# Attention scores one unit ahead on TensorE, and two additions into x one unit earlier on VectorE

**Profiler page.** How to read it: one execution, slowest core, us unless ns; L and a number is a source line. 1 busy time by engine, 2 the same in 40 slices (tenths; PEclk the granted TensorE clock), 3 DMA queues, 4 the chain that set the end, 5 groups by cost and what they waited for, 6 DMA issues and landing times.

```text
span 717.3 us, 13912 instructions
## 1 busy us (share of the span) xinstructions
PE 557.5 (78%) x5668; PEld 403.4 (56%) x5668; DVE 405.2 (56%) x597; ACT 370.4 (52%) x791; POOL 147.3 (21%) x115
## 2 busy tenths in 40 slices
PE   0187868577967686668999999998639999999980
PEld 0044546454545571345564556666528999997560
DVE  5889998868899367883755545453461121111223
ACT  6986887457786615754557555644321222222212
POOL 1000000000000125841009555520010322322210
PEclk9995687785597999988999999998758999999996
DMA  9500000000000100000000000000049999889825
GB/s 354 163 1 1 1 1 1 1 0 1 1 1 1 30 1 1 0 1 1 1 3 2 2 3 2 3 2 2 31 164 383 422 419 379 307 329 339 309 124 190
DMA packets 18479, 71.38 MB, mean 100 GB/s; under 512 B 4848, under 2 KB 9968, under 8 KB 14704
## 3 DMA queue, kind: packets, MB, share of 16 engines
q1 hardware_dynamic: 15408, 64.20, 23.6%
q0 software_dynamic: 1920, 5.25, 2.0%
q10 hardware_dynamic: 1088, 1.05, 0.4%
HBM read 65.77 MB, written 4.72 MB: 98 GB/s over the span
## 4 chain that ended last, share of the span: by engine, by line
PE 56%; DVE 26%; ACT 10%; issue 4%; DMA 2%; POOL 1%; SPq 0%; ACTq 0%; DVEq 0%; POOLq 0%
PE PS L1416 41%; DVE nmx L1017 3%; DVE arena L930 3%; DVE arena L927 3%; PE PS L1891 2%; PE PS L1454 2%; PE PS L1960 2%; ACT arena L604 1%; PE PS L1667 1%; DVE A L949 1%; PE PS L1532 1%; ACT arena L764 1%; DVE arena L1121 1%; PE PS L1492 1%; DMA arena<-ypair 1%
## 5 line engine op out<-in xcount | busy, mean ns | idle before, releaser
L1416 PE MATMUL PS<-arena 128*128 128x128 f32 (+6 forms) x1376 | 162.1, 296 | 17.1 <-DVE arena L1121 10.1
L1416 PEld LDWEIGHTS PS<-arena 128*128 128x128 f32 (+4 forms) x1376 | 129.3, 167 | 43.0 <-issue 26.1
L604 ACT ACTIVATE arena<-PS,nmx 128x128 f32<-128x128 f32 (+1 forms) x128 | 52.1, 424 | 44.8 <-DVE nmx L1017 44.8
L1469 PE MATMUL PS<-ident,arena 128*128 128x128 f32 x192 | 37.6, 350 | 32.6 <-ACT arena L591 30.5
L1364 DVE TENSOR_TENSOR R<-arena,PS 128x128 f32<-128x128 f32 x16 | 4.6, 288 | 89.3 <-ACT arena L858 89.2
L1469 PEld LDWEIGHTS PS<-ident,arena 128*128 128x128 f32 x192 | 29.1, 181 | 40.4 <-ACT arena L604 25.7
L383 POOL TENSOR_SCALAR arena<-ident,gcol 128x128 f32<-128x128 f32 x4 | 2.4, 601 | 234.0 <-DMA gcol<-in_gcol 234.0
L443 POOL TENSOR_TENSOR arena<-arena 128x1024 f32<-128x1024 f32 x16 | 37.8, 2367 | 41.1 <-DVE arena L1203 33.1
L475 POOL DMA_INDIRECT ypair<-arena,oid x20 | 19.8, 988 | 122.5 <-ACT arena L864 122.5
L1416 PE MATMUL PS<-arena,R 128*128 128x256 f32 x192 | 44.2, 380 | 0.6 <-ACT arena L864 0.6
L1416 PEld LDWEIGHTS PS<-arena,R 128*128 128x128 f32 x192 | 35.2, 190 | 5.1 <-issue 1.0
(11 more groups left out here) (299 smaller groups left out, 1202.9 us busy)
## 6 DMA issues: line engine op xcount, KB each, us to landing
arena<-in_moe SPq DMA_DIRECT2D x23, 1408.0 KB, 6.6
arena<-in_moe SPq DMA_DIRECT2D x23, 768.0 KB
inproj<-in_inproj SPq DMA_DIRECT2D x1, 1344.0 KB, 10.5
arena<-in_fT SPq DMA_DIRECT2D x1, 1024.0 KB, 4.9
xT<-in_xT SPq DMA_DIRECT2D x1, 1024.0 KB, 5.4
R<-in_w1T SPq DMA_DIRECT2D x1, 1024.0 KB, 7.4
R<-in_w2T SPq DMA_DIRECT2D x1, 1024.0 KB, 9.4
R<-in_w3T SPq DMA_DIRECT2D x1, 1024.0 KB, 11.5
```

The source lines that it names most:

```text
L604: sc.activation(pr[u % 2][:, j, 0:n], PS[:, 2 * (u % 2) + j // 2, (j % 2) * 256:(j % 2) * 256 + n], ACT.Exp, bias=nmx[:, u % 2, j:j + 1], ...
L1416: last = mm(dst, l, r, start=(n == 0), stop=(n == len(pairs) - 1))
L1469: last = nc.tensor.transpose(PSB[:, 4 * HALF + c:4 * HALF + c + P], pr[u % 2][:, j, k * P:(k + 1) * P], ident[:])
```

**Starting point.**

| what | value |
|---|---|
| the profiled execution: time, span in the trace | 719.14 us, 717.3 us |
| busy: TensorE, VectorE, ScalarE, GpSimd | 557.5, 405.2, 370.4, 147.3 us |
| mean granted TensorE clock | 0.875 |
| attention stage in the trace | about 48 to 250 us |
| chain that ended last, whole span: TensorE, VectorE, ScalarE | 56%, 26%, 10% |

**Computes.**

```python
x = x + attn(cond(x, f, f, w, u, cond_512), Wq, Wk, Wv, Wo)
# attn, B=4, T=256, D=256, 16 heads of 16:
q, k, v = heads(x @ Wq.T), heads(x @ Wk.T), heads(x @ Wv.T)
att = einsum('bhtd,bhsd->bhts', q, k) / sqrt(16) + causal_mask
z = einsum('bhts,bhsd->bhtd', softmax(att), v)
return merge(z) @ Wo.T
x = x + ffn(cond2(x, ...))
...
```

**Patch.** TensorE issues the scores of unit u + 1 where it issued those of unit u, with the first unit's scores ahead of the loop. VectorE adds the attention output of the first and second four units of each half at the end of units 7 and 11 of that half, and no longer after the maxima of units 8 and 12. Nothing else differs.

```diff
@@ VectorE
-                    if w % 4 == 0 and w >= 8:
-                        add_attention(u // 4 - 2)
                     if u + 4 * c < 7 * FRAME:
                         gate_part(u + 4 * c)
+                    if w in (7, 11):
+                        add_attention((u - 7) // 4)
@@ TensorE
+                scores(16 * c)
                 for w in range(18):
                     u = 16 * c + w
-                    if w < 16:
-                        scores(u)
+                    if w + 1 < 16:
+                        scores(u + 1)
                     if 1 <= w < 17:
                         turn(u - 1)
                     if w >= 2:
```

**Predicted.** The prediction bounded the gain by VectorE's 10.4 us of waits for scores in the attention stage. Its terms, -6 - 1 + 1 = -6 us, took 719.65 us to about 713.5 us, range 705 to 721.

**Outcome.** The edit hardly moved the run time (-0.43%).

The changed kernel took 716.72 us (median of 20 executions, 714.16 to 719.08) against 720.1 us before, measured beside it. The ratio is 0.9957, 95% interval 0.9942 to 0.9971: 3.1 us of 719.65 us less, clear of noise and far inside 2%. One of the 20 executions of the kernel before took 817.45 us and is left out of the ratio. The profiled execution took 718.28 us with a span of 716.5 us, so it lies above its own median and shows less of the gain than the medians do.

A forecast was written before the change was run, and what follows sets the result against it.

The forecast's parts named there:

- VectorE sets the pace: Attention stage: VectorE waits 10.4 us for scores, the most to be regained; ScalarE's 44.8 us of waiting for maxima stay.
- The first failed step: Units 6, 20 and 22 in front: waits for scores go, about 10.4 - 2 x 2.2 = 6 us gained.
- At units 12 and 28: About 2.2 us wait for scores goes, but the earlier addition waits for the projection: nothing gained or up to 1 us lost.
- The second failed step: Additions now in front of units 8 and 24: the prediction named no wait there and booked no term.
- 1 us won because TensorE's values wait less for the addition: Earlier addition frees TensorE's values, which waited 9.7 us for it; no more than 1 us gained, being beside VectorE's work.
- 1 us lost in turned blocks and reciprocals: Turning, values and reciprocal rows come 1.4 us or more later; some reaches VectorE in wide units: 1 us lost.
- The strongest way to the other side: ScalarE's copies before its exponentials cost 1 us in each of 16 wide units: about 729 us; slower by over 2% 0.03.

The follow-up runs named there:

- second pair of profiles: Kernel before and changed kernel each run and profiled once more, nothing else changed: 718.55 us before, 716.42 us changed (10 executions each).

**Why the prediction was wrong.**

I forecast 713.5 us, 6 us less than before, in a range of 705 to 721 us. The time was 716.72 us and the gain 3.1 us: right in direction and in the range, but half the size.

**The main cause of the measured outcome**: issuing the scores one unit ahead takes 7.0 us of waiting for scores from VectorE (10.4 to 3.4 us), and the addition into x, moved ahead of the next unit's maximum, puts 5.0 us of waiting for the output projection back (3.3 to 8.3 us); waits for reciprocals add 1.2 us. In a second pair of profiles it is 8.7 us less, 3.7 us more and 1.2 us more. The proof is the kernel with the scores ahead and the additions left after the maxima of units 8 and 12: 711.26 us, 8 us below the kernel before and some 5 us below the whole change, with the wait for scores at the same 3.4 us and that of the addition at 3.0 us. 1.8 us of what its trace gains over the whole change lie at a copy of the keys behind a projection that ran at the higher clock, and not at the additions.

The forecast of 6 us was a sum. Here it stands beside what VectorE's waits in the attention stage show, in us gained:

| term | forecast | first pair of profiles | second pair |
|---|---|---|---|
| waits for scores, at other units than 8, 12, 24, 28 | 6 | 3.8 | 3.8 |
| units 12 and 28, scores less addition | 0 | 1.4 | 1.5 |
| units 8 and 24, scores less addition | not in the sum | -2.8 | 0.0 |
| values wait less for the addition | 1 | nothing seen | nothing seen |
| reciprocals later | -1 | -1.2 | -1.2 |
| other waits, at the ends of the halves | not in the sum | -0.3 | -0.3 |
| sum | 6 | 0.9 | 3.8 |

From its first maximum to its end the stage was 0.9 us shorter in the first pair and 3.8 us in the second; the 3.1 us of the many executions lie between.

- *VectorE sets the pace, and its 10.4 us of waits for scores bound the gain, not the 44.8 us for which ScalarE waits on the maxima.* Right that VectorE sets the pace: ScalarE still waits 39.4 us for maxima, and from the first maximum to the end of the stage, less VectorE's waits, it is 170.1 to 170.4 us in eight profiles of six programs, with waits between 23.2 and 32.7 us. But 3.4 of the 10.4 us were not there to be gained, as the next step shows.
- *The first failed step: the places other than units 12 and 28 lose their waits for scores, about 10.4 - 2 x 2.2 = 6 us.* They lost 3.8 us, in both pairs of profiles. The first units of the two halves wait 1.3 and 2.1 us for their scores; the change issues these scores no earlier, and the 3.4 us stayed in every kernel measured. The sum booked them as gained, and took 2.2 us off for unit 28, which had waited only 1.04 us. That is 2.2 us too much in the term.
- *At units 12 and 28 the addition waits for the same projection, so nothing or up to 1 us lost.* The mechanism was right: the projection in front of unit 12 ended at 112.3 us where I had 112 to 113 us. The size was not: the waits of the addition were 0.93 and 0.88 us, against 2.16 and 1.04 us for scores before, so 1.4 us were gained.
- *The second failed step: the other two early additions cost nothing.* The sum had no term for the additions now in front of units 8 and 24. In the kernel before they stood behind a maximum and a normalisation and did not wait; ahead of them they waited 2.06 and 0.75 us in the first profile after, 0.79 and 0.74 us in the second. Set against that, unit 8 itself waited for its scores in the second profile before (1.54 us) and not in the first, so the term is -2.8 us in one pair and nothing in the other. With the projection put ahead of the scores in units 7 and 11 of a half, the waits of the four early additions fell from 4.6 to 0.7 us, but three maxima waited 1.6 us for their scores, and the time was the same, 716.46 us; with the additions put back it was 711.26 us. So the place of the addition is what cost the time.
- *1 us won because TensorE's values wait less for the addition.* Not shown. TensorE's wait fell from 9.7 to 5.5 us, but beside VectorE's work; the kernel with the scores ahead and the additions late has the same 5.5 us. The additions moved alone measured 716.27 us with an interval of the ratio that reaches past 1, so their own effect stays open.
- *1 us lost in turned blocks and reciprocals.* Right: the wait for reciprocals rose by 1.2 us. Putting the turn back ahead of the scores to win it back gave 0.9 us of it and cost 5 us in all (721.86 us). In its trace the addition waited 11.3 us where it had waited 8.3, and the projection in front of unit 12 ran at the lower clock; that these make up the 5 us is argued and not shown.
- *The strongest way to the other side, 1 us in each wide unit.* It did not come: VectorE's waits for what ScalarE makes (exponentials and reciprocals) rose by 1.2 us in all, 11.3 to 12.5 us.

The clock had a hand in the size, at unit 8 from execution to execution and not through the change. From 80 to 87 us, ahead of the projection of unit 7, the granted clock was 0.76 in the first profile before and 0.50 in the second; it was 0.50 in the first profile after and 0.84 in the second. Where it was 0.50, VectorE waited 1.54 us (before) and 2.06 us (after) at unit 8, where it was higher 0 and 0.79 us. So executions of one kernel differ there by more than 1 us. Granted 0.50 and 1.00 are TensorE's two levels, 1.2 and 2.4 GHz.

The Trainium skill, in "TensorE: Matmul & The Clock Gate", section "What's actually happening", says that the throttled state is the default and that activity releases it. At unit 12 of the changed kernel the trace agrees: after 2.43 us of idling TensorE worked from 105.44 us on without a wait, at 0.50 up to 110 us, and from 110 to 112 us it was granted 0.98. With the turn ahead of the scores it idled 2.27 us and was then busy for 8.74 of the 9 us from 106 to 115 us at a mean of 0.51; why the level rose in the one and not in the other is not shown.

The same skill, in "Perfetto Trace Analysis", section "Optimization Strategy", advises finding the gaps on the engine one optimises for and making what ends them start sooner. Here that held for the scores, and it has to be asked again of every instruction that the change moves on that engine: the addition got a gap of its own.

**What to carry to other kernels.**

Before the waits of a line are booked as a gain, look at each place where they stand: 3.4 of the 10.4 us here stood where the change issues nothing earlier. When an instruction is moved earlier on the engine that sets the pace, price the wait it will have in its new place at every place it stands, also where it waits for nothing now: what stands in front of it today may be what hides its input's delay. A consumer that frees a buffer early helps only if its producer is already done; behind one more piece of ready work (here 1.7 us of maximum and normalisation) it was free. On the engine that is run ahead, put first what needs least: the scores need only the exponentials, the turn needs the copy behind them as well. With the turn first the kernel took 721.86 us, with the scores first 716.72 us.

**What the runs showed of the hardware.**

The same 16 matmuls (L1416, 128x128, f32) took 2.05 us where the granted clock was 0.98 to 1.00 and 3.75 to 3.78 us where it was about 0.5. Ahead of unit 12 they took 3.65 and 3.76 us in the two profiles before, 2.05 us in both after, and 3.75 us with the turn first: at this place the order of TensorE's work went with the level. At unit 7 it did not, as two executions of one kernel differ there. What a level costs or gives back can show far from the place of an edit: at the end of the first half the copy of the keys, which no edit touches, waited 1.3 us in the two kernels whose last projection took 2.05 us there (scores ahead alone, and turn first) and 3.0 to 3.1 us in the others. And one profile of each kernel showed a gain of 1.2 us in the stage, a second pair 3.8 us: for an effect below 1% a single pair of traces tells the mechanism, but not the size.
